# Layer norm statistics taken during the convolution, and the edges' own term as eight fp32 matmuls in 32x64 tiles

### Which function is being tuned?

```python
# x: (32, 24, 56, 56) f32;  C = 24, F = 96, O = 48
h = depthwise_conv7x7(x, conv_w) + conv_b
h = h.transpose(0, 2, 3, 1)                       # NHWC
mu, var = mean(h, -1), var(h, -1)                 # over the 24 channels
h = (h - mu) * rsqrt(var + 1e-5) * ln_g + ln_b
h = gelu(h @ w1 + b1) @ w2 + b2
x = h.transpose(0, 3, 1, 2) * layer_scale + x

y = (fc1_w @ x + fc1_b) * fc1_s + fc1_t           # 1x1
nodes = windows of 8x8 of y                       # 49 windows an image, 64 nodes
xn = nodes / norm(nodes)
idx = top_k(-dist(xn, xn), 9)                     # the node itself is one of the nine
feat = concat([x_i, x_j - x_i], -1)               # x_j = nodes[idx]
h = max over the nine of gelu((feat @ ew.T + eb) * es + et)
out = (fc2_w @ h + fc2_b) * fc2_s + fc2_t + x
```

### What does the change do?

Layer norm: the bias goes in by one more row of the convolution's matmuls; a quarter of the first four channels' sum is taken off all channels as they leave PSUM; VectorE sums channels, ScalarE squares them and GpSimd adds the squares, group by group during the convolution, the last group in two halves. One chain for all rows then gives the inverse deviation (ScalarE's root, VectorE's reciprocal and a Newton step). The mean is no longer taken off the rows but off the weights, by `centre`. The copy of the turned strip goes from ScalarE to VectorE, weight preparation from VectorE to GpSimd and ScalarE.

Edges: the own term is one fp32 product of `wo` with the nodes `yb`, each node's column repeated eight times, in eight matmuls of 32x64 tiles per unit that open the banks; the `rep` series is gone, and with it the own half of the projection, the casts and the residuals. The two windows of a unit use the column halves in opposite order, which `ws` and `f2` follow. The diff, cut to its core (long removed stretches are shown by their first line; they stand in the kernel above):

```diff
-NCB = C // CB
+CGROUPS = ((0, 4), (4, 8), (8, 12), (12, 16), (16, 20), (20, 22), (22, 24))
+NCG = len(CGROUPS)
+NFULL = 5
+KB = KC + 1
...
+            def add_squares(k):
+                pool.wait_ge(s["ysq_taken"], k + 1)
+                at_least(pool, s["sqsum_done"], k - 1)
+                nc.gpsimd.tensor_tensor(sqsum[:, :, :].rearrange("p x c -> p (x c)"),
+                                        sqsum[:, :, :].rearrange("p x c -> p (x c)"),
+                                        ysq[:, k % 2].rearrange("p x c -> p (x c)"), ALU.add
+                                        ).then_inc(s["sqsum_done"], 1)
+            def layer_weights():
+                pool.wait_ge(s["par_in"], 16)
+                nc.gpsimd.tensor_tensor(w1g[:, :], P("w1"), P("ln_g").broadcast_to([128, F]), ALU.mult
+                                        ).then_inc(s["w1g_set"], 1)
+                nc.gpsimd.tensor_tensor(w2s[:, :], P("w2")[0:F, :], P("ls_row")[0:F, :], ALU.mult)
+                nc.gpsimd.tensor_tensor(b2s[:, :], P("b2"), P("ls"), ALU.mult).then_inc(s["pool_set"], 1)
...
-            def take_turned(m):
...
+            def square(k):
+                a, b = CGROUPS[k]
+                act.wait_ge(s["conv_left"], k + 1)
+                if k < NFULL:
+                    at_least(act, s["sqsum_done"], k - 2)
+                    to = ysq[:, k % 2] if k else sqsum[:, :, :]
+                else:
+                    act.wait_ge(s["sqsum_done"], NFULL - 2)
+                    to = ysq[:, NFULL % 2, :, a - CB * NFULL:b - CB * NFULL]
+                nc.scalar.activation(to, cv[:, :, a:b], ACT.Square).then_inc(s["ysq_taken"], 1)
...
-            nc.scalar.activation(warm[:, :], mhalf[:, 0:1], ACT.Gelu)
+            nc.scalar.activation(warm[:, :], mhalf[:, 0:1], ACT.Sqrt, scale=-1.0)
             act.wait_ge(s["first_in"], 16)
             nc.scalar.copy(identb[:, :], P("ident"))
             nc.scalar.mul(minusb[:, :], P("ident"), -1.0)
             nc.scalar.copy(negb[:, :, :], P("negi").unsqueeze(1).broadcast_to([128, 4, NN])
                            ).then_inc(s["const_set"], 1)
-            for h in range(2):
...
+            for k in range(NCG):
+                square(k)
+            act.wait_ge(s["v_done"], 1)
+            nc.scalar.activation(root[:, :], v1[:, :], ACT.Sqrt).then_inc(s["root_done"], 1)
+            small_sums()
+            act.wait_ge(s["centred"], 1)
+            nc.scalar.copy(w1c[:, :], bank[:, EARLY_D, 0:F]).then_inc(s["act_set"], 1)
+            nc.scalar.activation(warm[:, :], mhalf[:, 0:1], ACT.Gelu)
+            act.wait_ge(s["act_set"], 2)
             for m in range(NSTRIP + 1):
-                if m + 3 < NSTRIP:
-                    square(m + 3)
-                if m + 1 < NSTRIP:
-                    take_turned(m + 1)
...
+            def shift():
+                dve.wait_ge(s["conv_mm"], 1)
+                nc.vector.tensor_reduce(first4[:, :], bank[:, 0, 0:CB * PC].rearrange("p (c x) -> p x c", c=CB), AX,
+                                        ALU.add).then_inc(s["first_sum"], 1)
+                dve.wait_ge(s["first_sum"], 1)
             def conv_leave(k):
+                a, b = CGROUPS[k]
                 dve.wait_ge(s["conv_mm"], k + 1)
-                nc.vector.tensor_tensor(cv[:, :, CB * k:CB * k + CB].rearrange("p x c -> p c x"),
...
+                nc.vector.scalar_tensor_tensor(cv[:, :, a:b], first4[:, :].unsqueeze(2).broadcast_to([128, PC, b - a]),
+                                               -1.0 / CB,
+                                               bank[:, k, 0:(b - a) * PC].rearrange("p (c x) -> p x c", c=b - a),
+                                               ALU.mult, ALU.add).then_inc(s["conv_left"], 1)
+            def add_up(k):
+                dve.wait_ge(s["conv_left"], min(k, NFULL) + 1 if k < NFULL else NCG)
+                if k:
+                    dve.wait_ge(s["total_done"], k)
+                nc.vector.tensor_reduce((ysum if k else total)[:, :], cv[:, :, CB * k:CB * k + CB], AX, ALU.add
+                                        ).then_inc(s["ysum_done" if k else "total_done"], 1)
+                if k:
+                    dve.wait_ge(s["ysum_done"], k)
+                    nc.vector.tensor_tensor(total[:, :], total[:, :], ysum[:, :], ALU.add
+                                            ).then_inc(s["total_done"], 1)
+            def inverse_std():
+                dve.wait_ge(s["sqsum_done"], NFULL - 1)
+                nc.vector.tensor_reduce(sq_full[:, :], sqsum[:, :, :], AX, ALU.add).then_inc(s["stats"], 1)
+                dve.wait_ge(s["total_done"], NFULL + 1)
+                nc.vector.scalar_tensor_tensor(msq[:, :], total[:, :], 1.0 / (C * C), total[:, :], ALU.mult, ALU.mult
+                                               ).then_inc(s["stats"], 1)
+                dve.wait_ge(s["ysq_taken"], NCG)
+                nc.vector.tensor_reduce(sq_last[:, :], ysq[:, NFULL % 2], AX, ALU.add).then_inc(s["stats"], 1)
+                dve.wait_ge(s["stats"], 3)
+                nc.vector.scalar_tensor_tensor(sq_full[:, :], sq_full[:, :], 1e-5 * C, sq_last[:, :], ALU.add, ALU.add
+                                               ).then_inc(s["stats"], 1)
+                dve.wait_ge(s["stats"], 4)
+                nc.vector.scalar_tensor_tensor(v1[:, :], sq_full[:, :], 1.0 / C, msq[:, :], ALU.mult, ALU.subtract
+                                               ).then_inc(s["v_done"], 1)
+                dve.wait_ge(s["root_done"], 1)
+                nc.vector.reciprocal(newt[:, :], root[:, :]).then_inc(s["stats"], 1)
+                dve.wait_ge(s["stats"], 5)
+                nc.vector.scalar_tensor_tensor(msq[:, :], newt[:, :], -0.5, newt[:, :], ALU.mult, ALU.mult
+                                               ).then_inc(s["stats"], 1)
+                dve.wait_ge(s["stats"], 6)
+                nc.vector.tensor_tensor(msq[:, :], msq[:, :], v1[:, :], ALU.mult).then_inc(s["stats"], 1)
+                dve.wait_ge(s["stats"], 7)
+                nc.vector.scalar_tensor_tensor(rs[:, :], msq[:, :], 1.5, newt[:, :], ALU.add, ALU.mult
+                                               ).then_inc(s["rs_done"], 1)
             def normalise(m):
-                dve.wait_ge(s["pow_done"], m + 1)
-                nc.vector.tensor_tensor(hn[:, m, 0:PS, 0:C], dev[:, m],
-                                        rs[:, m, :].unsqueeze(2).broadcast_to([128, PS, C]), ALU.mult
+                if m >= NSTRIP:
+                    return
+                dve.wait_ge(s["rs_done"], 1)
+                at = slice(PS * m, PS * m + PS)
+                nc.vector.tensor_tensor(hn[:, m, 0:PS, 0:C], cv[:, at, :],
+                                        rs[:, at].unsqueeze(2).broadcast_to([128, PS, C]), ALU.mult
                                         ).then_inc(s["hn_done"], 1)
-            def ln_step(j):
...
+            def take_turned(m):
+                if m >= NSTRIP:
+                    return
+                dve.wait_ge(s["turn_mm"], m + 1)
+                at_least(dve, s["exp_mm"], IMGS * (m - 1))
+                nc.vector.tensor_copy(hnt[:, m % 2, :], bank[:, T_BANK, 0:LT]).then_inc(s["hnt_done"], 1)
...
-            dve.wait_ge(s["first_in"], 16)
-            for k in range(NCB):
+            shift()
+            for k in range(NFULL):
                 conv_leave(k)
+                add_up(k)
+            conv_leave(NFULL)
+            conv_leave(NFULL + 1)
+            add_up(NFULL)
+            inverse_std()
             dve.wait_ge(s["hn_zeroed"], 1)
-            channel_sum(0)
...
+            normalise(0)
+            normalise(1)
+            take_turned(0)
+            normalise(2)
+            take_turned(1)
             dve.wait_ge(s["xres_in"], 16)
+            dve.wait_ge(s["pool_set"], 1)
             dve.wait_ge(s["rne_set"], 1)
             for m in range(NSTRIP + 1):
-                ln_step(m + 3)
-                if m == 2:
-                    edge_weights()
-                if m == 3:
-                    own_weights()
+                normalise(m + 3)
                 for point in range(2):
                     if (m, point) in MLP_SPREAD_AT:
                         spread_norm(MLP_SPREAD_AT[m, point])
                     prepare(*MLP_AT.get((m, point), (None, 0)))
                     if point == 0 and m:
                         residual(m - 1)
+                    if point == 0:
+                        take_turned(m + 2)
...
-                    mm(bank[0:F, EXP_BANK[k], 0:turned(k)], w1g[r, :], hnt[r, m % 2, 0:turned(k)],
+                    mm(bank[0:F, EXP_BANK[k], 0:turned(k)], w1c[r, :], hnt[r, m % 2, 0:turned(k)],
...
-                    last = mm(bank[0:GR, PBQ[q], 4 * O:4 * O + V * NN],
-                              ws[NN * q:NN * q + NN].rearrange("p i o -> p (i o)")[:, 0:GR],
-                              yb[NN * q:NN * q + NN, 2 * n:2 * n + V, :].rearrange("p w i -> p (w i)"),
```

(118 more changed lines are left out.)

173 lines of the change are left out of this document (62 added, 111 removed).

### Where does the old version spend its time?

How to read it: one execution, slowest core, us unless ns; L and a number is a source line. 1 busy time by engine, 2 the same in 40 slices (tenths; PEclk the granted TensorE clock), 3 DMA queues, 4 the chain that set the end, 5 groups by cost and what they waited for, 6 DMA issues and landing times.

```text
span 214.2 us, 6287 instructions; the slowest of 8 cores (207.6 to 214.2 us)
## 1 busy us (share of the span) xinstructions
PE 190.5 (89%) x2488; PEld 100.4 (47%) x2488; DVE 152.9 (71%) x471; ACT 128.2 (60%) x220; POOL 64.7 (30%) x37
## 2 busy tenths in 40 slices
PE   1496857799969899999999999999999999999891
PEld 1395523244525435455454555545454554444440
DVE  0244974462451618999998889989988999998792
ACT  2300128867573266876678688766786676767660
POOL 9500398396603002324413050460406040000000
PEclk9999985967995569999999999999999999999997
DMA  6999500000033030443533534334354334435311
GB/s 140 260 328 333 190 3 0 2 0 0 5 99 103 2 98 5 116 115 78 122 92 93 141 99 106 102 100 103 104 142 104 98 76 102 134 103 148 120 54 43
DMA packets 13069, 21.74 MB, mean 102 GB/s; under 512 B 7728, under 2 KB 8752, under 8 KB 12912
## 3 DMA queue, kind: packets, MB, share of 16 engines
q1 hardware_dynamic: 13040, 21.34, 36.8%
HBM read 19.53 MB, written 1.81 MB: 100 GB/s over the span
## 4 chain that ended last, share of the span: by engine, by line
PE 74%; DMA 9%; DVE 7%; POOL 4%; issue 2%; ACT 2%; SPq 1%; DVEq 0%; ACTq 0%; POOLq 0%
PE bank L871 31%; DMA cw<-in_conv 7%; PE bank L854 5%; PE bank L795 5%; PE bank L827 5%; PE bank L751 4%; PE bank L728 4%; POOL rs L278 4%; PE bank L683 3%; PE bank L694 3%; PE bank L734 3%; PE bank L760 3%; PE bank L812 2%; PE bank L741 2%; DMA idx_d<-idx 2%
## 5 line engine op out<-in xcount | busy, mean ns | idle before, releaser
L871 PE MATMUL bank<-hot,pb 64*64 64x512 bf16 x588 | 59.7, 388 | 0.0
L871 PE MATMUL bank<-rep,pb 64*64 64x512 bf16 x588 | 58.5, 379 | 0.0
L566 DVE TENSOR_REDUCE cw<-cv 112x128 f32<-112x1152 f32 (+1 forms) x26 | 33.5, 1297 | 1.7 <-ACT cv L409 1.5
L283 POOL TENSOR_TENSOR rn<-nv,mhalf 112x16 f32<-112x16 f32 x7 | 22.5, 3209 | 40.4 <-DVE hsq L507 40.4
L566 DVE TENSOR_REDUCE cw<-dev 112x128 f32<-112x1152 f32 x24 | 31.9, 1340 | 0.1
L409 ACT ACTIVATE cv<-bank 112x1024 f32<-112x1024 f32 (+1 forms) x26 | 25.9, 994 | 8.1 <-PE bank L871 8.1
L541 DVE MAX8 t<-bank 128x8 f32<-128x64 f32 x98 | 15.3, 217 | 20.5 <-PE bank L795 20.5
L409 ACT ACTIVATE dev<-bank 112x1024 f32<-112x1024 f32 x24 | 24.7, 1027 | 6.8 <-PE bank L871 6.8
L871 PEld LDWEIGHTS bank<-hot,pb 64*64 64x64 bf16 x588 | 17.6, 107 | 23.4 <-issue 12.5
L383 ACT CAST pb<-bank 128x384 bf16<-128x384 f32 (+1 forms) x25 | 11.9, 478 | 23.6 <-PE bank L854 21.9
L288 POOL TENSOR_TENSOR xa<-cw,yb 128x448 f32<-128x448 f32 x7 | 11.0, 1578 | 48.2 <-ACT cw L351 48.2
(11 more groups left out here) (79 smaller groups left out, 259.0 us busy)
## 6 DMA issues: line engine op xcount, KB each, us to landing
idxb<-idx_d SPq DMA_DIRECT2D x49, 256.0 KB, 4.0
cw<-in_conv SPq DMA_DIRECT2D x5, 704.0 KB, 11.7
xr<-in_xres SPq DMA_DIRECT2D x1, 1568.0 KB, 20.4
out<-x SPq DMA_DIRECT2D x7, 224.0 KB, 3.8
cw<-in_conv SPq DMA_DIRECT2D x2, 352.0 KB, 4.3
par<-in_params SPq DMA_DIRECT2D x1, 625.0 KB, 16.9
idx_d<-idx SPq DMA_DIRECT2D x24, 8.0 KB, 2.5
par<-in_params SPq DMA_DIRECT2D x1, 108.0 KB, 5.7
```

Source lines behind the costliest of these rows:

```text
L283: nc.gpsimd.tensor_tensor(rn[:, :], nv[:, :], mhalf[0:KP, :], ALU.pow).then_inc(s["rn_done"], 1)
L566: nc.vector.tensor_reduce(og[0:GR, q, 2 * n:2 * n + V, :].rearrange("p w i -> p (w i)"), ge[n % 2][0:GR, q, 0:V * NN, :], AX, ALU.max).the ...
L871: last = mm(bank[NN * i:NN * i + NN, EB + 2 * q + v, :], pb[rows, n % NPB, part, q, 2 * kind + i, :], moving, start=part == 0 and kind == ...
```

### How fast was the old version?

| what | value |
|---|---|
| median of 3 runs | 217.26 us (217.05 to 222.77) |
| profiled execution, its own time | 216.24 us |
| its span, slowest core / granted clock | 214.2 us / 0.93 |
| TensorE (PE) busy | 190.5 us, 89% |
| VectorE (DVE) busy | 152.9 us, 71% |
| ScalarE (ACT) busy | 128.2 us, 60% |
| GpSimd (POOL) busy | 64.7 us, 30% |
| chain that ended last, share of TensorE | 74%, gather line L871 31% |
| L871 gather, `hot` / `rep` | 588 matmuls each, 388 / 379 ns each |
| L827 projection, 192 columns fp32 | 96 matmuls, 346 ns each |
| L854 residual of the split, 192 columns bf16 | 88 matmuls, 251 ns each |
| L383 bf16 part out of PSUM, 384 columns | 25 casts, 478 ns each |
| L566 maximum over the nine | 50, 1297 to 1340 ns each |
| L278 power for a strip (GpSimd) | 7, 2653 ns each |

### What was expected?

The prediction took GpSimd's powers to starve TensorE in the MLP's stage, and TensorE, then VectorE, to bound the edges' stage. 217.3 - 6 (front) - 6 (edges) gave about 205 us, range 198 to 212.

### Faster or slower?

New time over old: 0.9713, so faster.

The medians of 4 runs each are 212.02 us with the change and 217.63 us before it, 5.6 us apart. The ratio is 0.9713 (95% interval 0.9671 to 0.9755), 2.9% faster or 6.2 us. The ratios and the mean spans given here leave out slow runs, in which one die lagged behind the other or the time was over 1.5% above the fastest; the medians include them. The gain is half of the 12 us forecast, and 212.02 us lies just outside the range, which ended at 212.

The account below looks back on a forecast made before the run.

Parts of the forecast that it names:

- The front: Before the edges' stage: one root replacing seven GpSimd powers starts gelus 3.5 us earlier, later strips save 2.5; 6 us.
- The forecast's own figures, 4 and 2.5 us: MLP start: 4 us from last evacuation to first normalised strip, then 2.5 us for turn, copy and expansion.
- The edges' stage: Edges' stage: TensorE, busy 20.00 of 20 us, is relieved by the new own term; gain taken as 6 us.
- TensorE's saving: Edges' stage: each unit loses some 0.6 us of TensorE, about 15 us over 24.5 units.
- Six waves of gathering matmuls: Edges' stage: the six waves per unit that go, one every 0.22 us, cost 1.3 us.
- That price: Edges' stage: eight new own matmuls in eight different tiles cost 0.9 us, from the expansion's 1.03 us.
- The projection: Edges' stage: its columns are halved, like the residual's, counted within the 0.6 us saved per unit.
- The wait for both gelus of the unit before: Edges' stage: the new own term also waits for these gelus; named before taking 6 us, no separate size.
- What of it would show: Edges' stage: VectorE's work, 18.74 of 20 us, leaves at most 8 us over some 134 us; 6 taken.
- The way to slower: Edges' stage: TensorE, no longer full, loses its clock; a stage a tenth longer gives some 225 us; chance of slower 0.04.

### Why the prediction missed

**The main cause.** The change took 6.2 us off a 217 us kernel, where 12 were forecast, 6 for each of its two parts. Neither part gave its 6: the mean span of a core fell from 211.9 us to 208.2 with the new layer norm alone, to 208.0 with the new edges alone, and to 206.2 with both. The larger miss is in the edges' stage, which in the profiled executions went from 140.7 to only 139.0 us. TensorE saved 0.40 us in half of the stage's units and 0.08 to 0.30 in the others, less than the 0.6 forecast, and the way of the neighbours' indices through DRAM and back, slack before, became the chain that ended last there. With that round trip started a unit earlier the stage of the changed kernel took 136.1 us on every core, while the same edit (the spread then reads the indices of the unit before) on the old kernel moved it only from 140.7 to 139.8.

**The front, forecast 6 us from layer norm: mis-sized too, at about 4.** The forecast was that GpSimd's powers were the start's limit, and that one chain for all rows would start the gelus 3.5 us earlier and save 2.5 us later on. The first gelu came 2.5 us earlier on core 0 (32.77 to 30.25) and 2.9 on the mean of the cores; with layer norm alone it was 1.8. The forecast's own figures, 4 and 2.5 us behind an evacuation that ended at 22.45, give 3.8 us. And it read the row of four powers, 10.36 us from 25.02, as standing between the last evacuation and the first gelu, but they end at 35.38, behind it. Two of them ended before it. The rows of the kernel before show what it waited for (core 0):

```profile
27.76 0.51 DVE L482 TENSOR_TENSOR hn<-dev,rs 128x336 f32<-128x336 f32 x1 [0.51 <-POOL rs L278]
...
30.31 0.51 DVE L482 TENSOR_TENSOR hn<-dev,rs 128x336 f32<-128x336 f32 x1 [0.60 <-POOL rs L278]
...
32.28 0.58 ACT L325 COPY hnt<-bank 128x512 f32<-128x512 f32 x1 [2.05 <-PE bank L674]
```

The first strip was normalised at 27.76 and the second at 30.31, each on its power, and the first strip's gelu stood in ScalarE's order behind the copy of the second strip at 32.28. So two powers and that copy held it; the change took away both, for the copies went to VectorE.

In the changed kernel the chain from the last evacuation to the first normalised strip took 5.3 us (20.81 to 26.13, half of the pair of products) where 4 was estimated, the reciprocal of 98 columns alone 0.77 us; the last evacuation, in turn, ended 1.6 us earlier. Then the strip waited about 1.5 us for TensorE, which still ran warming matmuls.

The profiled executions of the two kernels show a front 6.3 us shorter (72.0 to 65.7), but that isn't layer norm's figure. With layer norm alone the front was 67.4 us, and the MLP's last two gelus started 4.2 us earlier than before (at 60.2 for 64.4, means of the cores). About 1 us of the front's gain is the edges': from those gelus to the first self term the cores with a clock of 0.50 took 8.1 us with the old edges and 7.1 with the new. The rest varies with the execution. Three more profiles with the new front and new edges (the spread a unit early, the own matmuls left out, both) had mean fronts of 67.3, 66.6 and 67.7 us, and two more of the old front (the new edges alone, the spread a unit early on the old kernel) 69.8 us each. On these means, 66.8 for 70.5, the front gave 3.7 us.

One thing was left out of the forecast: the front is the part of the kernel in which the granted clock varies from core to core, and the time is the slowest core's. In the changed kernel with the spread a unit early, all eight stages took 136.0 to 136.3 us, yet the spans went from 199.0 to 208.7 us, as the fronts went from 62.8 (core 6) to 72.6 us (core 2). Busy time by stretch of these two cores, core 2 first:

```profile
33.00:45.00 12.00, 12.00 (x85) 5.35 (x88) 4.82 (x10) 6.78 (x13) 1.91 (x1) 0.72 0.00 1
45.00:60.00 15.00, 13.46 (x110) 6.80 (x101) 4.99 (x22) 7.00 (x15) 5.94 (x4) 0.66 0.02 2
60.00:72.00 12.00, 11.57 (x90) 5.82 (x89) 4.88 (x30) 4.17 (x10) 1.85 (x2) 0.50 0.38 89
```

```profile
33.00:45.00 12.00, 10.43 (x92) 5.27 (x88) 5.34 (x13) 8.87 (x17) 3.78 (x2) 1.00 0.01 2
45.00:60.00 15.00, 12.62 (x147) 7.38 (x146) 6.38 (x33) 8.01 (x17) 5.92 (x5) 0.91 0.30 72
60.00:72.00 12.00, 11.46 (x124) 5.91 (x122) 5.94 (x28) 5.94 (x12) 0.00 (x0) 0.68 0.36 89
```

The columns are the stretch, its length, busy us of PE, PEld, DVE, ACT and POOL, then the clock: 0.72, 0.66, 0.50 against 1.00, 0.91, 0.68 for the same program. A mean gain in the front is thus worth what the unluckiest core keeps of it.

**The edges' stage, forecast 6 us: the step that failed.** It had two parts.

*TensorE's saving, forecast 0.6 us a unit, was 0.29 on the mean and 0.40 at best.* This term of the sum was mis-sized. Six waves of gathering matmuls went, 1.3 us, as forecast. But the eight own matmuls took 1.04 us for 0.9. That price came from a row of the MLP's expansion, 1.03 us, read as four matmuls of 512 columns and four of 384 in four row tiles. It was half of that, for an fp32 matmul is recorded twice. Over the seven strips the kernel before has

```profile
L683 PE MATMUL bank<-hnt,w1g 32*96 32x512 f32 x28 | 9.9, 787 | 0.7 <-ACT hnt L325 0.7
L683 PE MATMUL bank<-hnt,w1g 32*96 32x384 f32 x28 | 8.2, 636 | 0.0
```

28 records of each form, so two matmuls of 512 and two of 384 a strip, each in a tile of its own, in 1.03 us. Read so, the row gives no less than 1.03 us for eight matmuls of 512 columns side by side, and 1.04 was measured. The self term, now one matmul to a window, grew from 0.31 to 0.44 us. The projection, whose moving columns were halved and which had been counted as a gain, took 0.41 us for 0.43: each of its weight loads has 128 fp32 columns as before and takes 188 ns at full clock in both kernels. These are the rows of the kernel before (core 3); from start to start they give 0.31 and 0.43 us, where the new edges have 0.44 and 0.41:

```profile
119.46 0.48 PE L751 MATMUL bank<-yb,ws 64*112 64x128 f32 x4
119.77 0.49 PE L827 MATMUL bank<-wp,yb 64*128 64x192 f32 x4
120.20 0.95 PE L734 MATMUL bank<-par,cw 128*112 128x4 f32 x8
```

The Trainium skill ("TensorE: Matmul & The Clock Gate", section "LDWEIGHTS (loading the stationary operand)") says that a load's time goes by its columns and not by its rows. Among the fp32 loads of the stage the trace agrees: 129 to 131 ns for 64 columns with 32 or 64 rows, 173 for 112, 188 for 128. Among the bf16 loads it doesn't: 105 to 108 ns for 64 columns and 97 for 128 (the residual's, in the kernel before).

The wait for both gelus of the unit before costs where no work is slotted in between: such units went from 4.79 to 4.71 us only (TensorE waited 0.3 us there for ScalarE), and the stretch from the last self term to the end grew from 8.85 to 9.91 us on core 0. Units with the output's projection (fc2) gained 0.22 to 0.30 us, and the units with norm's turn right after them 0.15; in the former TensorE's weight load waits for VectorE's last addition, 0.5 us at the longest (core 0, round trip off).

*What of it would show, forecast "at most 8, I take 6", was 1.7.* VectorE's share was taken as the only other limit, 18.74 of 20 us. The limit that came first was a latency: 3.2 us of write, 0.45 us of issue, 4.6 us of spread, one-hot and the next search make a loop of 10.6 us over two units, and no engine is busy for most of it, so no share of busy time showed it. In VectorE's rows it shows as a wait for the spread: 6.1 to 8.1 us on the eight cores of the changed kernel, 1.4 to 5.2 before. Taking it off gave back 2.9 us. Taking the own matmuls off instead gave 4.6 us, both 7.8 us. So the stage of the changed kernel is held by two limits that lie close together, with VectorE not far below. Even with the round trip started early in both kernels the change was worth 3.7 us in the stage, and not 6.

**The way to slower** was that TensorE, less busy, would lose its clock in the stage. In the changed kernel it kept 1.00 on all eight cores from 80 to 180 us, busy for 17.8 to 20.0 of each 20 us. That was a near thing and in part luck: with the new edges alone, whose TensorE has the same work there, three of eight cores were granted 0.91 between 120 and 140 us, busy for 17.9 to 18.9 of 20 us. With the work cut further, by leaving out the own matmuls, it fell to 0.74 in one stretch. So the mechanism is real here and sets in at about what this change took off.

### What carries over to other kernels?

When a full engine is relieved, the next limit can be a loop of latencies with no busy engine in it. Before forecasting, follow a datum round (here search, write, read back, one-hot, search) and divide by the number of units it is ahead; if that is near the present pace, most of the saving stays there. Price a matmul by its weight load as well as by its moving columns, count matmuls and not records where an fp32 matmul is recorded twice, and a gain in a stretch where the clock differs among the cores by its worst core.

### What did the runs show of the hardware?

- Eight fp32 matmuls of 512 columns in eight tiles of 32x64 took 1.04 us together, a fifth less than the six waves of four bf16 matmuls of 512 columns in 64x64 tiles that they replace (1.3 us).
- The evacuation of a PSUM bank with 392 columns took 562 ns on VectorE when it wrote `cv` four neighbouring values at a time and read PSUM with a stride, and 1119 ns when it read PSUM in order and wrote every value with a stride. The operation differs as well (L455 and L528), so the order is the likely cause and not a shown one.
- Taking work off TensorE in a stage where it was full cost it clock: 0.91 on three of eight cores in one stretch of 20 us with the new edges alone, and with the own matmuls left out 0.74 in a stretch in which it was still busy for 17.97.
- The clock at the end of the front is worth 3.3 us to a core: with the old edges the stretch from the MLP's last two gelus to the first self term took 8.1 us at a granted clock of 0.50 (1.2 GHz) and 4.8 at 1.00 (2.4 GHz), and the stage's first unit up to 8.1 for 5.7.
